# First attention of an eight-stage model: the maximum is taken off the raw scores by GpSimd, and one exponential per head follows the transposes

**Trace summary.** The page is one execution under the profiler, slowest core; times in us unless marked ns, Lnnn a source line. Parts: engine busy times, 40 slices in busy tenths (PEclk is TensorE's granted clock), DMA queues, the critical chain, the costliest instruction groups (busy, mean ns, idle before and its releaser), DMA issues. The chain is left out here.

```text
span 4678.3 us, 120083 instructions
## 1 busy us (share of the span) xinstructions
PE 4183.1 (89%) x40024; PEld 2939.9 (63%) x40024; DVE 3197.1 (68%) x11744; ACT 2653.5 (57%) x6717; POOL 875.1 (19%) x667
## 2 busy tenths in 40 slices
PE   4888887989989699999999997879999999999887
PEld 3666664667766466666666663447777777777643
DVE  6888886557665555555655557976666666666699
ACT  4898985312223366666666662346666666666532
POOL 2221212223222333333333332100000000000011
PEclk9999998989999899999999999999999999999999
DMA  5334332000000111221111110000000000000000
GB/s 100 36 36 37 35 36 28 0 8 0 0 3 0 19 23 24 25 25 23 22 22 22 22 23 14 0 19 2 1 1 1 1 1 1 1 1 1 10 16 18
DMA packets 137245, 76.95 MB, mean 16 GB/s; under 512 B 10896, under 2 KB 135216, under 8 KB 136368
## 3 DMA queue, kind: packets, MB, share of 16 engines
q1 hardware_dynamic: 136880, 72.44, 12.6%
HBM read 14.74 MB, written 4.19 MB: 4 GB/s over the span
## 5 line engine op out<-in xcount | busy, mean ns | idle before, releaser
L2121 PE MATMUL banks<-r_kt,r_spread 128*32 128x256 f32 x8224 | 617.0, 390 | 57.7 <-ACT r_prob L1920 37.4
L1920 ACT ACTIVATE r_prob<-banks,r_nmax 128x256 f32<-128x256 f32 x1026 | 463.3, 521 | 326.8 <-DVE r_nmax L2003 318.3
L2003 DVE TENSOR_REDUCE r_nmax<-banks 128x2 f32<-128x512 f32 x513 | 353.3, 689 | 348.5 <-PE banks L2127 335.6
L779 DVE CUSTOM_DVE_ANT_0 c_sc<-banks,c_mask 128x128 f32<-128x128 f32 (+1 forms) x1028 | 322.0, 350 | 275.4 <-PE banks L874 268.6
L709 ACT ACTIVATE c_prob<-c_sc,c_nmax 128x128 f32<-128x128 f32 (+1 forms) x1026 | 454.9, 450 | 89.7 <-DVE c_nmax L779 53.3
L373 ACT ACTIVATE a_prob<-a_sc,a_nmax 128x256 f32<-128x256 f32 x1026 | 450.0, 504 | 48.5 <-DVE a_nmax L445 41.7
L445 DVE CUSTOM_DVE_ANT_0 a_sc<-banks,a_bias 128x256 f32<-128x256 f32 x1028 | 388.0, 417 | 115.0 <-PE banks L545 98.2
L874 PE MATMUL banks<-c_k,c_q 128*128 128x128 f32 (+1 forms) x2060 | 446.2, 340 | 0.2 <-DVE c_nmax L779 0.2
L204 POOL TENSOR_TENSOR g_xh<-x_stream,moments 128x512 f32 (+1 forms) x36 | 37.5, 1043 | 1727.7 <-DVEq L1097 1317.0
L2010 DVE COPY r_pt<-banks 128x512 f32<-128x512 f32 x256 | 275.2, 1075 | 123.6 <-PE banks L2137 123.6
L874 PEld LDWEIGHTS banks<-c_k,c_q 128*128 128x128 f32 x2060 | 288.1, 191 | 78.4 <-issue 69.3
(11 more groups left out here) (284 smaller groups left out, 8742.7 us busy)
## 6 DMA issues: line engine op xcount, KB each, us to landing
a_stack<-a_parts SPq DMA_DIRECT2D x408, 64.0 KB
r_stack<-r_parts SPq DMA_DIRECT2D x408, 64.0 KB
x_stream<-in_x SPq DMA_DIRECT2D x8, 512.0 KB, 7.3
a_bias<-in_a_bias SPq DMA_DIRECT2D x4, 1024.0 KB, 8.6
out<-x_stream SPq DMA_DIRECT2D x16, 256.0 KB, 2.3
g_w<-in_g_w SPq DMA_DIRECT2D x2, 512.0 KB
f_w<-in_f_w SPq DMA_DIRECT2D x4, 128.0 KB
g_w_in<-in_g_in SPq DMA_DIRECT2D x2, 256.0 KB
```

The source lines that it names most:

```text
L779: ins = nc.vector.tensor_tensor_reduce(out=sc[:, at, span], in0=ps_s[:, s % 2, span], in1=in1, scale=1.0, scalar=BIG, op0=ALU.add, op1=ALU ...
L1920: ins = nc.scalar.activation(prob[:, s % 2, i, :], ps_s[:, s % 2, i * SEQ:(i + 1) * SEQ], ACT.Exp, bias=nmax[:, s % 2, i:i + 1], scale=-1.0)
L2003: nc.vector.tensor_reduce(nmax[:, s % 2, :], ps_s[:, s % 2].rearrange("p (i k) -> p i k", i=2), AX.X, ALU.min).then_inc(m_done, 1)
L2121: nc.tensor.matmul(ps_s[row:row + width, s % 2, i * SEQ:(i + 1) * SEQ], spread[:, u, q0 + j].rearrange("p h t -> p (h t)"), kt[:, u, :], s ...
```

**Starting point.**

| what | before |
|---|---|
| median of three runs | 4665.85 us (4654.99 to 4668.62) |
| profiled execution | 4680.36 us, span 4678.3 us, granted clock 0.969 |
| busy over the span | PE 4183.1 us, DVE 3197.1 us, ACT 2653.5 us, POOL 875.1 us |
| 500 to 600 us, within the stage | PE 88.98, DVE 88.16, ACT 89.64, POOL 17.96 us of 100; clock 0.98 |
| 800 to 850 us, behind the stage | PE 47.74, DVE 26.70, ACT 16.73, POOL 12.51 us of 50; clock 1.00 |

**Task.**

```python
q, k, v = heads(x @ Wq + bq), heads(x @ Wk + bk), heads(x @ Wv + bv)
scores = jnp.einsum('bhid,bhjd->bhij', q, k) / jnp.sqrt(jnp.float32(dk))
bias = rel_emb[:, rel_idx]
attn = jax.nn.softmax(scores + bias[None], axis=-1)
out = jnp.einsum('bhij,bhjd->bhid', attn, v)
```

**Modification.** ScalarE writes the high bf16 part of q and k itself, so GpSimd's split has three operations, placed behind heads 10, 11 and 12 of a batch. GpSimd rewrites a head's scores in place as `-score + minimum` (`less_max`); for heads 5 and 13 ScalarE does it. TensorE transposes these raw differences, and ScalarE takes one exponential per head from PSUM into `pt`. `prob`, `copy_pt` and VectorE's part in the eviction are gone.

```diff
@@ stack_up (SyncE)
                 sp.wait_ge(parts_done, n + 1)
+                if later(n, 2):
+                    sp.wait_ge(s_ready, NH * (n - 1))
@@ GpSimd
-            def split(n):
-                pool.wait_ge(qk_sb, n + 1)
-                if later(n):
-                    pool.wait_ge(stacked, STACK * n)
-                hi, mid, lo = (parts[:, k] for k in range(3))
-                step(nc.gpsimd.tensor_tensor(hi, qk[:, :, :], zero..., ALU.add))
...
+            def split(n, part):
+                if part == 0:
+                    pool.wait_ge(qk_sb, n + 1)
+                    nc.gpsimd.tensor_tensor(rest[:, :, :], qk[:, :, :], hi, ALU.subtract).then_inc(rest_done, 1)
+                elif part == 1:
+                    nc.gpsimd.tensor_tensor(mid, qk[:, :, :], hi, ALU.subtract).then_inc(mid_done, 1)
+                else:
+                    pool.wait_ge(rest_done, n + 1)
+                    pool.wait_ge(mid_done, n + 1)
+                    nc.gpsimd.tensor_tensor(lo, rest[:, :, :], mid, ALU.subtract).then_inc(parts_done, 1)
+            def less_max(n, s):
+                at = s % DEPTH
+                pool.wait_ge(m_done, n * NH + s + 1)
+                pool.sem_inc(passed_pool, 1)
+                for qt in range(TPB):
+                    ins = nc.gpsimd.tensor_scalar(sc[:, at, qt, :], sc[:, at, qt, :], -1.0, nmax[:, at, qt:qt + 1],
+                                                  ALU.mult, ALU.add)
+                ins.then_inc(less_done, 1)
+            def batch(n, u):
+                for s in range(NH):
+                    if s not in BY_ACT:
+                        less_max(n, s)
+                    if s in (10, 11, 12):
+                        split(n + 2, s - 10)
@@ copy_qk (ScalarE, at head 9)
                 if later(n):
                     act.wait_ge(parts_done, n)
+                    act.wait_ge(stacked, STACK * n)
+                nc.scalar.activation(parts[:, 0, 0, :], ps_qk[:, 0:SEQ], ACT.Identity, bias=bqk[:, 0:1], scale=scale)
+                nc.scalar.activation(parts[:, 0, 1, :], ps_qk[:, SEQ:2 * SEQ], ACT.Identity, bias=bqk[:, 1:2])
                 nc.scalar.activation(qk[:, 0, :], ...)
                 nc.scalar.activation(qk[:, 1, :], ...).then_inc(qk_sb, 1)
@@ exps (ScalarE)
-                for qt in range(TPB):
-                    ins = nc.scalar.activation(prob[:, at, qt, :], sc[:, at, qt, :], ACT.Exp,
-                                               bias=nmax[:, at, qt:qt + 1], scale=-1.0)
-                ins.then_inc(e_done, 1)
+                act.wait_ge(t_done, h + 1)
+                if s % GH == 0 and (g > 1 or later(n)):
+                    act.wait_ge(av_done, n * NG + g - 1)
+                nc.scalar.activation(pt[:, g % 2, s % GH], ps_t[:, s % 2].rearrange(...), ACT.Exp, scale=1.0).then_inc(e_done, 1)
@@ transpose_p (TensorE)
-                pe.wait_ge(e_done, n * NH + s + 1)
+                pe.wait_ge(less_act or less_done, the head's count)
                 if s >= 2 or later(n):
-                    pe.wait_ge(co_done if s % 2 else ce_done, n * (NH // 2) + s // 2)
+                    pe.wait_ge(e_done, n * NH + s - 1)
...
-                                                  prob[:, s % DEPTH, qt, kt * P:(kt + 1) * P], c["ident"][:, :])
+                                                  sc[:, s % DEPTH, qt, kt * P:(kt + 1) * P], c["ident"][:, :])
```

More of the change, by code:

```diff
@@ L261, in attention_bias_stage @@
     DEPTH = 4
+    BY_ACT = (5, 13)
     with nc.cleanup_on_exit(), ExitStack() as ctx:
@@ L265, in attention_bias_stage @@
         wq, wk, wv, bv = (sb(n, [P, D]) for n in ("wq", "wk", "wv", "bv"))
-        bqk, zero = sb("bqk", [P, 2]), sb("zero", [P, 2])
+        bqk = sb("bqk", [P, 2])
         bias = sb("bias", [P, NH, TPB, SEQ])
@@ L276, in attention_bias_stage @@
         nmax = sb("nmax", [P, DEPTH, TPB])
-        prob = sb("prob", [P, DEPTH, TPB, SEQ])
         pt = sb("pt", [P, 2, GH, TPB, SEQ])
@@ L285, in attention_bias_stage @@
         ps_f = c["psum"][:, 6:8]
-        passed = sem("passed")
+        passed, passed_pool = sem("passed"), sem("passed_pool")
         weights, bias_in, preset, cleared, bias_neg, bq_ready = (
             sem(n) for n in ("weights", "bias_in", "preset", "cleared", "bias_neg", "bq_ready"))
[L290 to L293, removed]
+        xh_done, xt_ps, xt_sb, qk_ps, v_ps, qk_sb, v_sb, rest_done, mid_done, parts_done, stacked, less_act = (
+            sem(n) for n in ("xh_done", "xt_ps", "xt_sb", "qk_ps", "v_ps", "qk_sb", "v_sb", "rest_done", "mid_done", "parts_done", "stacked", "less_act"))
+        s_ready, m_done, less_done, t_done, e_done, av_done, o_done, f_ps, f_done, dve_chain = (
+            sem(n) for n in ("s_ready", "m_done", "less_done", "t_done", "e_done", "av_done", "o_done", "f_ps", "f_done", "dve_chain"))
         STACK = 16 * 2 * NTERM
@@ L315, in _ @@
             stack_up(0, 0)
-            sp.wait_ge(preset, 4)
+            sp.wait_ge(preset, 3)
             stack_up(1, 1)
@@ L323, in _ @@
             nc.gpsimd.memset(va[:, :, :, :, :], 0.0).then_inc(preset, 1)
-            nc.gpsimd.memset(zero[:, :], 0.0).then_inc(preset, 1)
             nc.gpsimd.memset(stack[:, 1], 0.0).then_inc(preset, 1)
-            pool.wait_ge(preset, 3)
+            pool.wait_ge(preset, 2)
             nc.gpsimd.memset(va[:, :, :, :, DH:DH + 1], 1.0).then_inc(preset, 1)
-            def split(n):
-                pool.wait_ge(qk_sb, n + 1)
-                if later(n):
-                    pool.wait_ge(stacked, STACK * n)
-                step, settle, steps = chain(pool, pool_chain, n * 2)
-                hi, mid, lo = (parts[:, k] for k in range(3))
[L335 to L342, removed]
@@ L344, in _ @@
-            split(0)
-            split(1)
-            each_pair(pool, c["batches"], lambda n, u: split(n + 2))
+            hi, mid, lo = (parts[:, k] for k in range(3))
+            def split(n, part):
[8 more added lines that the diff above has]
+                    nc.gpsimd.tensor_tensor(lo, rest[:, :, :], mid, ALU.subtract).then_inc(parts_done, 1)
@@ L348, in _ @@
+            for n in range(2):
+                for k in range(3):
+                    split(n, k)
+            each_pair(pool, c["batches"], batch)
         @block.scalar
@@ L363, in copy_qk, with less_max @@
                     act.wait_ge(parts_done, n)
+                    act.wait_ge(stacked, STACK * n)
+                nc.scalar.activation(parts[:, 0, 0, :], ps_qk[:, 0:SEQ], ACT.Identity, bias=bqk[:, 0:1], scale=scale)
+                nc.scalar.activation(parts[:, 0, 1, :], ps_qk[:, SEQ:2 * SEQ], ACT.Identity, bias=bqk[:, 1:2])
                 nc.scalar.activation(qk[:, 0, :], ps_qk[:, 0:SEQ], ACT.Identity, bias=bqk[:, 0:1], scale=scale)
                 nc.scalar.activation(qk[:, 1, :], ps_qk[:, SEQ:2 * SEQ], ACT.Identity, bias=bqk[:, 1:2]).then_inc(qk_sb, 1)
-            def exps(n, s):
[L368 to L371, removed]
-                for qt in range(TPB):
-                    ins = nc.scalar.activation(prob[:, at, qt, :], sc[:, at, qt, :], ACT.Exp,
-                                               bias=nmax[:, at, qt:qt + 1], scale=-1.0)
-                ins.then_inc(e_done, 1)
[L377 to L380, removed]
+            def less_max(n, s):
+                at = s % DEPTH
+                act.wait_ge(m_done, n * NH + s + 1)
+                for qt in range(TPB):
+                    ins = nc.scalar.activation(sc[:, at, qt, :], sc[:, at, qt, :], ACT.Identity, bias=nmax[:, at, qt:qt + 1],
+                                               scale=-1.0)
+                ins.then_inc(less_act, 1)
+            def exps(n, s):
+                h, g = n * NH + s, s // GH
+                act.wait_ge(t_done, h + 1)
+                if s % GH == 0 and (g > 1 or later(n)):
                     act.wait_ge(av_done, n * NG + g - 1)
-                nc.scalar.activation(pt[:, g % 2, j], ps_t[:, s % 2].rearrange("p (k q) -> p k q", k=TPB),
-                                     ACT.Copy).then_inc(co_done, 1)
+                nc.scalar.activation(pt[:, g % 2, s % GH], ps_t[:, s % 2].rearrange("p (k q) -> p k q", k=TPB), ACT.Exp,
+                                     scale=1.0).then_inc(e_done, 1)
             def copy_out(n, g):
@@ L393, in batch @@
                 for s in range(NH):
[L394 to L398, removed]
+                    if s + 1 in BY_ACT:
+                        less_max(n, s + 1)
+                    exps(n, s)
                     if s == 2 and later(n):
@@ L404, in batch @@
                         copy_qk(n + 2)
-                    if s % 2 == 0 and s:
-                        copy_pt(n, s - 1)
                     if s in (6, 10, 14):
@@ L413, in _ @@
             copy_xt(1, 1)
-            exps(0, 0)
+            copy_qk(1)
             each_pair(act, c["batches"], batch)
-            copy_pt(c["batches"] - 1, NH - 1)
             copy_out(c["batches"] - 1, NG - 1)
@@ L441, in maxima @@
```

(20 more changed lines are left out.)

**Estimate beforehand.** The loop of stack copies, projections and split was taken to bound the first attention: 15.7 + 1.5 + 3.5 + 2.1 + 0.3 = 23.1 us, 2.7 more than before, 86 us over some 32 batches. Forecast 4752 us, range 4722 to 4835.

**Effect.** Change in run time: +1.9%.

The changed kernel takes 4748.35 us (median of 4 runs, 4746.49 to 4757.1) against 4661.41 us for the kernel before, which had one more run since (median of 4): a ratio of 1.019, 95% interval 1.0168 to 1.0212. It is slower by 87 us.

What follows compares the result with a forecast made beforehand.

Steps and rivals of the forecast that it cites:

- The loop before: First attention, old kernel: split and stack copies wait for nothing else and pace the batch; 20.44 us, copies 15.7, split 4.7.
- The loop after: First attention, changed kernel: copies, ScalarE's projections, split operations, two subtractions and semaphores take 23.1 us a batch, 2.7 more.
- Both hide below 23: First attention: GpSimd by itself needs about 18.3 us a batch, ScalarE about 15, so neither sets the pace.
- GpSimd's operation: GpSimd's subtraction on a head's scores: sized from a like operation at 482 ns, about 2.1 us for two heads.
- the slower case: First attention: a subtraction takes 0.85 us beside VectorE, so GpSimd paces at 27 us; kernel about 4880 us.
- The other side: First attention: stack copies land in 11.5 us, loop 18.9 us, kernel about 4618 us; faster was given 0.09.

**Why the prediction was right in its time, and where its reasoning was not.**

The forecast was 4752 us, and 4748.35 was measured. Its argument was one loop: the twelve copies into the stack must land before ScalarE may write the projections into the single buffer, then GpSimd splits them, then the next copies start; the change would stretch that loop by 2.7 us a batch. It added that GpSimd and ScalarE by themselves would hide below the loop's 23 us.

**The main cause: the change lengthened the preparation loop and at the same time gave GpSimd's split a place in the walk of the heads (the fixed order in which they pass VectorE, GpSimd, TensorE and ScalarE), and both now need about 24 us a batch, where a batch took 21.9 before.** Each was removed by itself and both together. With a second buffer of parts, which takes the loop out, the changed kernel took 4720.78 us; with the split moved two heads later, which brought TensorE's longest wait for GpSimd from 4.5 to 0.7 us, 4713.00 us; with both, 4621.06 us. One alone gives back 28 and 35 us by the medians, some 39 each by the ratios to the kernel before (1.0190 falls to 1.0107 and 1.0106); both together give 127 to 131, since behind either limit the other stands close.

**The loop before: right.** GpSimd's split waited for the stack copies every time. With a second buffer of parts the old kernel took 4616.94 us against 4672.39 beside it, 20.17 us a batch, at about 94% busy on TensorE and VectorE and 96% on ScalarE.

**The loop after: right in kind, but its growth was smaller than forecast.** With the split moved later and one buffer of parts, ScalarE waited for the copies in every batch of the stretch looked at, and a batch took 22.79 us with one subtraction inside the loop. The changed kernel has two, by estimate 0.9 us more: 23.7, where the forecast had 23.1. Its own trace agrees: 16.9 us from the split's end to the last landing of the copies, 1.6 for the projections and 5.2 for the split with its two subtractions. The subtractions were sized at 2.1 us for two heads and took 1.8 (0.90 us each, from a head's start to the next split operation's); the projections take 1.6 from the first's start to the split's, against 1.5. The copies were sized from one batch, 15.7 us; over the stage the wait was 463.5 us in 27 batches, 17.2 us each. This stood on both sides of the difference and so fell out of it. The growth of the loop is then some 1.8 us a batch, not the 2.7 forecast; the batch grew by 2.45 us, because the walk beside the loop adds the rest.

**"Both hide below 23": the step that failed.** GpSimd's 14 heads and the split were added up to 18.3 us, as busy time, and the order of its program was left out. It takes the split between heads 10 and 12; the split needs projections that ScalarE makes behind head 9's exponential, which needs head 9's transposes. So GpSimd, already through head 10, stands 2.85 us or more in each batch, 83.2 us in 25 batches; head 11 comes late; TensorE stands 2.3 us and more. With the loop taken out this walk still needed 23.88 us, TensorE's half clock behind each gap included; with the split moved as well, 20.63. With all three split operations in one piece, which takes the subtractions out of the loop but brings head 11 later still, the kernel took 4801.66 us, 2.09 us more a batch; there the copies too were issued late, since they wait for scores that TensorE forms behind head 11. The forecast was met by luck in part: the limit that it had left out happens to lie beside the one that it had worked out.

**GpSimd's operation: right.** The subtraction took 479 ns beside VectorE's reductions, as the like operation of a later stage had (482 ns), and not the 0.85 us of the slower case. The Trainium skill, GPSIMD Engine Reference, Specifications, says that GpSimd shares its SBUF interfaces with VectorE, with contention where VectorE runs in a two-port mode or has two inputs in SBUF. VectorE's reduction here has one input in PSUM, and it took 420 ns against 417 before, so these runs show no such contention for this pair.

**The other side: the copies would land sooner.** The forecast allowed for copies of 11.5 us, a figure with no row behind it, and a kernel of 4618. It did not come: in the run where the loop sets the pace the projections started 16.8 us behind the split, against a wait of 17.2 us before, though VectorE and ScalarE are a quarter to a third less busy than before (66 and 60 of 100 us, from 500 to 600 us, against 88 and 90).

**What the change gains where nothing else binds: nothing measurable.** With both limits out the changed kernel takes 4621.06 us and the old one, with its loop out, 4616.94; their intervals overlap. VectorE and ScalarE stand at 72% and 65% in the one and near 95% in the other, but TensorE, whose work is the same, is above 90% busy in both.

**The half clock: not worth a measurable time with the loop in; its share of the walk is open.** Behind each gap TensorE's granted clock was 0.50 for some microseconds. With 14 idle transposes in the gap the clock from 200 to 600 us rose from a mean of 0.91 to 0.97, and the kernel took 4741.91 us, not distinguishable from 4748.35. The loop, at about 23.7 us, was still there, so a batch of 24.31 us could not gain much. With the loop out, the move of the split that took the gap away also brought the clock from about 0.91 to 1.00, and no run tells the two apart. The Trainium skill, TensorE: Matmul & The Clock Gate, Terms, puts the penalty at the throttled time times the share of the clock withheld. By that, an estimate: the throttled time fell from about 74 to 24 us of these 400, which would be worth some 25 us of them. The runs do not agree: the whole kernel fell by 6 us.

**What to carry to other kernels.**

Giving a light engine work in the main walk makes every wait of its old side job a wait of the walk: place such a job by when its input is ready, not by where the engine has room. When an engine's busy time sums to less than the period, follow its program in order once through a batch before calling it hidden. And when removing one limit gives back little, look for a second of the same length before calling the first one wrong: here one alone gave 28 or 35 us, both 127.

**What the runs showed of the hardware that was not expected.**

TensorE fell to its lower clock once in nearly every batch, after a gap of only 2.3 us with little around it: 0.50 granted from 517 to 522 us. Filled with transposes whose result is overwritten, the same gap left the clock at 0.98 in the stretches from 200 to 400 us. And while the loop of copies was in, a half clock of that extent, 0.91 on average, cost so little that its removal can't be told from none.
